# Expert weights of the last mixture: split ahead into bf16 halves, held in SBUF and addressed by a register, with blocks of 128 tokens

## The diff under test

The constant `SB` goes from 256 to 128, so there are 39 blocks of 128 rows in place of 23 of 256, and 16 base units of 128 in place of eight of 256; 12 of them stand ahead of the blocks and four behind. During the second attention, each of the 16 rounds fetches a sixteenth of all nine weight sets (128x2448 float32), ScalarE makes the high half, GpSimd the low half in two pieces, and both are stored to DRAM. The last stage loads the nine split sets (2.2 MB each) into SBUF once. TensorE reads the offset of a block's expert into a register and addresses the weights by it. The up products of a unit go to three banks of PSUM in place of six groups on four banks; the 64-row rest of the down product is stacked, so that one pass of 128 rows covers the high and the low half of it. The token rows and small tiles move into room that is free at the time.

```diff
-SB = 256
+SB = 128
 NB = (2 * TOK + E1 * (SB - 1)) // SB
+WORDS1 = W1 + (HF1 + 1) * D
+CW = (E1 + 1) * WORDS1 // NT
@@ stage_attention1, SyncE
+            def fetch(a):
+                wait(sp, low_ready, (a.t - 1) * 2)
+                sp.dma_start(whole[:, a.b, :], ins["f1_words"][:, ds(a.t * CW, CW)]).then_inc(whole_loaded[a.b], 16)
+            def store(a):
+                sp.wait_ge(low_ready, a.t * 2 + 2)
+                for hl in range(2):
+                    sp.dma_start(K.split[hl, :, ds(a.t * CW, CW)], halves[:, a.b, hl, :]).then_inc(halves_stored[a.b], 16)
@@ stage_attention1, GpSimd
             def step(a):
-                for j in range(2):
-                    folds(a, j)
+                folds(a, 0)
+                words_low(a, 0)
+                folds(a, 1)
                 scale(a, 0)
                 if has(a, 1):
                     low(a.at(1))
                 scale(a, 1)
+                pool.wait_ge(S["feat_ready"], a.t * 2 + 2)
+                words_low(a, 1)
+            def words_low(a, half):
+                cols = slice(half * CW // 2, (half + 1) * CW // 2)
+                pool.wait_ge(high_ready, a.t + 1)
+                pool.tensor_tensor(out=halves[:, a.b, 1, cols], in0=whole[:, a.b, cols], in1=halves[:, a.b, 0, cols],
+                                   op=ALU.subtract).then_inc(low_ready, 1)
@@ stage_attention1, ScalarE, end of a round
+            def words_high(a):
+                act.wait_ge(whole_loaded[a.b], a.turn * 16 + 16)
+                wait(act, halves_stored[a.b], a.turn * 32)
+                act.activation(halves[:, a.b, 0, :], whole[:, a.b, :], ACT.Copy).then_inc(high_ready, 1)
@@ stage_moe1, SyncE
-            weights.load(sp, E1, 0)
+            weights.load(sp, E1, weights.base_loaded)
+            for e in range(E1 - 2):
+                weights.load(sp, e, weights.loaded)
             sp.wait_ge(S["expert_ready"], 1)
+            weights.load(sp, E1 - 2, weights.loaded)
+            sp.wait_ge(S["sent"], 16 * 2 * NT)
+            sp.wait_ge(S["up_ps"], HU * NU)
             def fetch(n):
...
-                weights.load(sp, expert, 1 - n.b)
...
-                sp.dma_start(xr[:, n.b, :, :], slots[ds(b * SB, SB), :].rearrange("(p a) m -> p a m", a=TU)).then_inc(xr_loaded[n.b], 16)
+                sp.dma_start(xr[:, n.b, :], slots[ds(b * SB, SB), :]).then_inc(xr_loaded[n.b], 16)
+            fetch(tile(HU))
+            fetch(tile(HU + 1))
+            weights.load(sp, E1 - 1, weights.loaded)
+            blocks(sp, fetch, HU + 2)
@@ stage_moe1, GpSimd
-            over(pool, 0, NT // 2, low)
-            weights.take_low_up(pool, 0, 0, 2, 1)
-            over(pool, NT // 2, NT, low)
-            weights.take_low_down(pool, 0, 0, 2)
+            over(pool, 0, NT, low)
@@ stage_moe1, TensorE
+            def expert(n):
+                pe.reg_load(place[n.b], plan.expert[0:1, ds(n.t - HU, 1)])
+            def chosen(n):
+                at = pe.snap(place[n.b], min_val=0, max_val=(E1 - 1) * weights.SPAN)
+                return lambda c0, n: words[:, c0:c0 + (E1 - 1) * weights.SPAN + n][:, ds(at, n)]
             def down(n, ...):
-                for a in range(TU):
-                    parts = [(hh, wh, c) for hh, wh in ((0, 0), (1, 0), (0, 1)) for c in range(NH)]
+                parts = [(hh, wh, c) for hh, wh in ((0, 0), (1, 0), (0, 1)) for c in range(HF1)] + [(0, 0, HF1), (0, 1, HF1)]
             def step(n):
+                expert(n)
                 up_block(n)
                 transposes(n.at(1))
                 down_block(n.at(-1))
@@ stage_moe1, VectorE
             plan.totals(dve, chain, ps_r)
+            plan.places(dve, chain, work, ps_r)
+            plan.slots(dve, S["slot_ready"])
             gated(tile(1))
             lows(tile(1))
             take_base(tile(0))
-            plan.places(dve, chain, work, ps_r)
-            plan.slots(dve, S["slot_ready"])
```

More of the change, by code:

```diff
@@ L10 @@
+import math
 from contextlib import ExitStack
@@ L1080, with __init__ @@
 class Plan:
-    def __init__(self, nc, ctx, K):
+    def __init__(self, nc, ctx, K, weights):
         sb = lambda n, shape, dt=F32: ctx.enter_context(nc.sbuf_tensor("plan_" + n, shape, dt))
-        self.words = sb("words", [P, NT, RW])
-        self.rows = self.words[:, :, :].bitcast(BF16)
+        room = weights.b[:, (E1 - 1) * weights.SPAN:(E1 - 1) * weights.SPAN + 2 * NT * RW]
+        self.rows = room.rearrange("p (t n) -> p t n", t=NT)
+        self.words = room.bitcast(F32).rearrange("p (t n) -> p t n", t=NT)
+        self.spare, self.used = weights.b[:, (E1 - 2) * weights.SPAN:(E1 - 1) * weights.SPAN].bitcast(F32), 0
         self.slot = sb("slot", [P, 2 * NT], mybir.dt.uint32)
@@ L1099, in __init__ @@
         self.edge = sb("edge", [P, TOK // SB])
-        self.run = [sb(f"run{b}", [P, 2 * NT, E1]) for b in range(2)]
-        self.over = sb("over", [P, E1, TOK // SB])
+        self.run = [self.room([2 * NT, E1]) for b in range(2)]
+        self.over = self.room([E1, TOK // SB])
         self.ends = [sb(f"ends{b}", [P, 2 * E1]) for b in range(2)]
-        self.place = sb("place2", [P, NT, E1])
+        self.place = self.room([NT, E1])
         self.slotf = sb("slotf", [P, 2, NT])
-        self.past = sb("past", [P, NB, E1])
+        self.past = self.room([NB, E1])
         self.expertf = sb("expertf", [P, NB])
@@ L1204 @@
 class ExpertWeights:
-    UP, DOWN = W1, W1 + HF1 * D
-    WORDS = W1 + HF1 * D + D
+    WORDS, SPAN = WORDS1, 2 * WORDS1
     def __init__(self, nc, ctx, K):
[L1213 to L1254, removed]
+        self.split = K.split
@@ new lines, in __init__, with load, columns @@
+        self.b = ctx.enter_context(nc.sbuf_tensor("w1_b", [P, (E1 + 1) * self.SPAN], BF16))
+        self.base_loaded, self.loaded = K.sem("w1_base_loaded"), K.sem("w1_loaded")
+    def load(self, eng, e, sem):
+        dst = self.b[:, e * self.SPAN:(e + 1) * self.SPAN].rearrange("p (h n) -> p h n", h=2)
+        eng.dma_start(dst, self.split[:, :, e * self.WORDS:(e + 1) * self.WORDS].rearrange("h p n -> p h n")).then_inc(sem, 16)
+    def columns(self, i):
+        return [((half * HF1 + c) * P) for half in range(2) for c in (2 * i, 2 * i + 1)] if i < 2 else [4 * P, 2 * HF1 * P, (HF1 + 4) * P]
@@ L1607, in stage_attention1 @@
         S = {n: K.sem("b_" + n) for n in names}
+        whole_loaded = [K.sem(f"b_whole_loaded{b}") for b in range(2)]
+        halves_stored = [K.sem(f"b_halves_stored{b}") for b in range(2)]
+        high_ready, low_ready = K.sem("b_high_ready"), K.sem("b_low_ready")
         block = ctx.enter_context(nc.Block())
@@ L1619, in _, with step @@
                 sp.dma_start(blank[:, :, D:RW], tail[:, :, :]).then_inc(K.slots_cleared, 16)
+            def fetch(a):
[5 more added lines that the diff above has]
+                    sp.dma_start(K.split[hl, :, ds(a.t * CW, CW)], halves[:, a.b, hl, :]).then_inc(halves_stored[a.b], 16)
+            def step(a):
+                store(a)
+                fetch(a.at(2))
+            fetch(tile(0))
+            fetch(tile(1))
+            over(sp, 0, NT - 2, step)
+            store(tile(NT - 2))
+            store(tile(NT - 1))
+            for b in range(2):
+                sp.wait_ge(halves_stored[b], 32 * (NT // 2))
         THROUGH = [("f00", -1), ("f01", -1), ("f10", -1), ("f11", -1), ("y0", -2), ("y1", -2),
@@ L1982, in stage_moe1 @@
     U = TOK // SB
-    HU = 6
+    HU = 12
     N = U + NB
-    assert HU % 2 == 0
+    assert HU % 4 == 0 and SB == P
     NH = HF1 + 1
-    TU = SB // P
+    NU = 3
     QT = 4
-    wb = weights.b
-    DOWN = weights.DOWN
+    words = weights.b
     with ExitStack() as ctx:
@@ L2003, in stage_moe1 @@
[L2003 to L2006, removed]
-        hf = sb("hf", [P, 2, NH, SB])
+        hf = sb("hf", [P, 2, NH, SB])
+        early = hf[:, :, :, :].rearrange("p b c m -> p (b c m)")
+        xn, xt = (early[:, i * 2 * D:(i + 1) * 2 * D].rearrange("p (b d) -> p b d", b=2) for i in range(2))
+        xr_rows = xT[:, 0, 0, 0:4 * RW].rearrange("p (b n) -> p b n", b=2)
@@ L2010, in stage_moe1 @@
-        fetched = weights.f[:, :, :].rearrange("p s n -> p (s n)")[:, 0:2 * NT * D].rearrange("p (q k n) -> p q k n", k=2, n=QT * D)
+        fetched = weights.b[:, 0:4 * NT * D].bitcast(F32).rearrange("p (q k n) -> p q k n", k=2, n=QT * D)
         identb = sb("identb", [P, P], BF16)
[L2012 to L2015, removed]
@@ L2016, in stage_moe1 @@
-        ps_t = [x[:, :].bitcast(BF16) for x in ps_x]
-        ps_g, ps_r = ps_d[1], ps_x[1]
+        ps = lambda n: ctx.enter_context(nc.psum_tensor("g_" + n, [P, 512], F32))
+        ps_u = [[ps(f"u{b}{i}") for i in range(NU)] for b in range(2)]
+        ps_d, ps_m = ps("d"), ps("m")
+        ps_t = ps_m[:, :].bitcast(BF16)
+        ps_x = [ps_u[1][2], ps_m]
+        ps_g, ps_r = ps_d, ps_m
         outs = nc.dram_tensor("expert_outputs", (2 * TOK + NB * SB, D), F32).ap()
-        rev_set = K.sem("g_rev_set")
```

(181 more changed lines are left out.)

90 lines of the change are left out of this document (46 added, 44 removed).

## The computation

```python
# x: 2048 tokens x 256; wgu: 256 x 1408; wd: 704 x 256
def _swiglu_mlp(x, wgu, wd, inter):
    gu = x @ wgu
    a = silu(gu[:, :inter]) * gu[:, inter:]
    return a @ wd
# out = base_mlp(x) for every token
#     + for the two of 8 experts that the gate picks for a token:
#       gate weight * expert_mlp(x)
```

## The kernel as it stood

| what | value |
|---|---|
| median of three runs | 1680.97 us (1679.31 to 1681.28) |
| profiled execution, own time / span | 1681.01 us / 1679.3 us |
| second attention, about 800 to 1215 us | TensorE busy 362.17, VectorE 318.53, ScalarE 155.33, GpSimd 195.53 us |
| gate of the last mixture, 1215 to 1262 us | TensorE 31.91, GpSimd 20.15 us; granted clock 0.54 |
| first six base units, 1262 to 1349 us | TensorE 78.22, GpSimd 43.36 us; granted clock 0.95 |
| blocks, 1349 to 1652 us | TensorE 302.48, GpSimd 256.45, ScalarE 194.29, VectorE 141.51 us; granted clock 1.00; 188 GB/s |
| end, 1652 to 1680 us | TensorE 17.17 us, then DMA and VectorE |
| GpSimd low half of a weight set's first part, L1246, 128x2816 | 5,528 ns each, 24 times |
| ScalarE high half, L1231, 128x1408 | 1,366 ns each, 48 times |
| scatter of token rows, L2093 | 32 indirect DMAs by GpSimd, 1,055 ns each |

### One profiled run, no edit

How to read it: one execution, slowest core, us unless ns; L and a number is a source line. 1 busy time by engine, 2 the same in 40 slices (tenths; PEclk the granted TensorE clock), 3 DMA queues, 4 the chain that set the end, 5 groups by cost and what they waited for, 6 DMA issues and landing times. The chain is left out here.

```text
span 1679.3 us, 29291 instructions
## 1 busy us (share of the span) xinstructions
PE 1404.3 (84%) x9863; PEld 1091.5 (65%) x9863; DVE 1124.6 (67%) x2316; ACT 782.3 (47%) x1431; POOL 766.3 (46%) x429
## 2 busy tenths in 40 slices
PE   3998898957776876766888888888768999999997
PEld 2887787846665543443666766676756677777775
DVE  7999992756664478976787777778536364444445
ACT  3566665533332155652343434343253366666661
POOL 0000000243331069973535455454242779999980
PEclk9999999979996998887999999999859999999999
DMA  4334330000000222516000000000011355665534
GB/s 203 109 142 150 129 134 0 1 1 1 0 0 18 86 81 89 167 59 118 1 1 1 0 0 0 0 0 1 1 52 60 132 209 193 220 222 199 196 137 163
DMA packets 53477, 137.61 MB, mean 82 GB/s; under 512 B 13569, under 2 KB 38497, under 8 KB 47265
## 3 DMA queue, kind: packets, MB, share of 16 engines
q1 hardware_dynamic: 49664, 126.45, 21.9%
q0 software_dynamic: 3744, 10.29, 1.7%
HBM read 118.15 MB, written 18.58 MB: 81 GB/s over the span
## 5 line engine op out<-in xcount | busy, mean ns | idle before, releaser
L1652 POOL TENSOR_TENSOR b_fold<-b_feat 128x1024 f32<-128x1024 f32 x32 | 75.2, 2349 | 218.1 <-ACT b_feat L1692 218.1
L2156 PE MATMUL g_u<-g_xg,w_b 128*128 128x256 bf16 x1518 | 171.5, 274 | 1.7 <-POOL w_b L1246 1.2
L2168 PE MATMUL g_d<-w_b,g_hb 128*128 128x256 bf16 x1116 | 162.5, 275 | 0.0
L2156 PEld LDWEIGHTS g_u<-g_xg,w_b 128*128 128x128 bf16 x1518 | 147.3, 98 | 22.3 <-POOL w_b L1246 1.3
L447 PE MATMUL ps_mean<-x,diag 128*128 128x256 f32 x512 | 118.3, 390 | 46.1 <-ACT diag L406 46.1
L2332 DVE TENSOR_TENSOR g_hf<-g_silu,g_u 128x256 f32<-128x256 f32 x186 | 75.8, 420 | 119.4 <-ACT g_silu L2273 119.0
L1766 PE MATMUL b_ps_f<-wb,b_xb 128*128 128x512 bf16 x576 | 139.5, 389 | 14.2 <-POOL b_xb L1664 11.9
L447 PEld LDWEIGHTS ps_mean<-x,diag 128*128 128x128 f32 x512 | 98.8, 195 | 64.8 <-ACT diag L406 45.9
L1706 ACT ACTIVATE b_fT<-b_ps_t 128x512 f32<-128x512 f32 x128 | 69.3, 592 | 145.9 <-PE b_ps_t L1777 145.9
L1408 POOL TENSOR_TENSOR h<-h,e_rnd 128x512 f32<-128x512 f32 x64 | 133.2, 2117 | 8.5 <-ACT e_rnd L1464 8.5
L2168 PEld LDWEIGHTS g_d<-w_b,g_hb 128*128 128x128 bf16 x1116 | 94.5, 97 | 64.4 <-issue 39.1
(11 more groups left out here) (262 smaller groups left out, 3254.4 us busy)
## 6 DMA issues: line engine op xcount, KB each, us to landing
w_f<-in_f_up SPq DMA_DIRECT2D x24, 1408.0 KB
x<-in_x SPq DMA_DIRECT2D x16, 2048.0 KB, 7.6
w_f<-in_f_down SPq DMA_DIRECT2D x24, 640.0 KB
e_grow<-gates SPq DMA_DIRECT2D x8, 1024.0 KB, 4.7
g_xr<-slots SPq DMA_DIRECT2D x23, 260.0 KB, 7.5
slots<-zero SPq DMA_DIRECT2D x1, 5888.0 KB, 22.6
w_f<-expert_outputs SPq DMA_DIRECT2D x8, 512.0 KB, 6.9
e_wu_f<-in_f_up SPq DMA_DIRECT2D x8, 352.0 KB, 5.3
```

Source lines behind the costliest of these rows:

```text
L1652: pool.tensor_tensor(out=fold[:, j, :, :], in0=f[:, :, 0:half], in1=f[:, :, half:F1], op=ALU.add).then_inc(S["folded"], 1)
L2156: last = pe.matmul(ps_u[bank][:, half * SB:(half + 1) * SB], wb[:, slot, wh, w0:w0 + P], x(xh, kc), start=(i == 0), stop=(i == len(parts) ...
L2168: last = pe.matmul(ps_d[n.b][:, a * D:(a + 1) * D], hb[0:w, n.b, hh, c, a * P:(a + 1) * P], wb[0:w, slot, wh, w0:w0 + D], start=(i == 0), ...
```

## On the chip

Slower: a run takes 3.4% more time than it did.

The kernel became slower: 1737.11 us median of four runs (1735.08 to 1739.83) against 1681.12 us, a ratio of 1.0336 with a 95% interval of 1.0319 to 1.0354. The forecast was 1619 us. The profiled execution took 1737.56 us, its span is 1735.8 us, 56.5 us more than before.

What follows compares the result with a forecast made beforehand. TensorE bounded the blocks before; after the change, 5.80 us of TensorE work with VectorE close gave a 6.3 us round. 1681 - 49 (blocks) - 13 (head) = about 1619 us, range 1590 to 1680.

Steps and rivals of the forecast that it cites:

- A block of 128 rows takes 66 x 56 ns for up, 4 x 56 for transposes and 17 x 111 for down, 5.80 us in all.: TensorE's work per block after the change, taken from matmul times in the kernel before: 5.80 us.
- Stacking the 64-row rest: In the blocks' down product: stacking removes the 64-row weight loads' waits of 210 ns each, 39.1 us over 186.
- The strongest way to slower: In the blocks: register addresses and loads hold TensorE to 8.5 us per block, total 1703 us; slower had chance 0.13.
- VectorE's turn limits the round to 6.3 us.: In the blocks: VectorE's work is about 4.3 us per block plus waiting for ScalarE's high half, so a 6.3 us round.
- The second attention doesn't grow.: GpSimd's two pieces, about 2.4 us each, fit idle times of 4.31 and 9.37 us; ScalarE's 2.4 us fits a gap.
- The head gets shorter by 13 us, and the end stays at 28.: Ahead of the blocks: no base-weight split in the gate (about 5 us), base units 67 us where 74; end unchanged.
- the forecast's own mark: The end of the first block's round, at 1357.2 us in the kernel before, from which the blocks' time was counted.
- in place of -49: Blocks to the last down: 294 us before, 245 after by 38 rounds of 6.3 and one of 5.6, saving 49 us.

## Afterwards

### Why the prediction was wrong

The main cause of the slowdown is that TensorE's queue has to work out 44 weight addresses from a register in each block's up product (and 12 in its down). These instructions start 124 ns apart, so 56 of them take 6.9 us, more than the 5.76 us that TensorE's own work takes. With the addresses and the register load left out (each block then uses one of two fixed weight sets), and all else as changed, the kernel took 1629.7 us in place of 1737.1; with nearly all the loads left out alone it took 1722.6, so the addresses cost 92.9 us and the loads 14.6. With 22 more addresses in each up it took 1846.4 us, with 22 fewer (the low halves of the weights left out there) 1634.4. The second cause is a wait of 27.9 us at the start of the second attention: moving two DMA issues ahead gave 24.3 us back. With both taken away the kernel took 1600.3 us, 81 us under the kernel before; that kernel leaves the choice of the expert out, so it shows what the two costs are and is no kernel to use.

Point by point:

- *A block of 128 rows takes 66 x 56 ns for up, 4 x 56 for transposes and 17 x 111 for down, 5.80 us in all.* This was right for matmuls at fixed addresses: the base units took 3.69 us for up (55.9 ns each) and 1.86 for down (109 ns each), and blocks at fixed addresses had rounds of 5.76. Stacking the 64-row rest did remove the waits of 64-row weight loads (109 ns per down matmul in place of 141). The step that failed is that these prices, read from rows with fixed addresses, were carried to blocks whose weights are addressed by a register. There up took 5.83 us and a round 8.70.
- *The strongest way to slower: TensorE's issue can't keep 56 ns once every address comes from a register, at 8.5 us per block.* This came true almost to the number (8.70), but no row stood behind the 8.5, so the nearness is in part luck, and it had a chance of 13%. It could have had a price: in the trace before, base units in a loop take their token address from a register, and TensorE's queue shows 16 address instructions there, four in each of four units:

```profile
L2156 PEldq FUSED_REGOPS  x16: 46/46/46, 1286.1 to 1324.1; - x16
```

By the 46 ns of their record, the separate addresses of a block (44 + 12) would take 2.6 us of queue time and look harmless. But no two of those 16 start less than 124 ns apart, and seven of the twelve gaps within a unit are 124 to 134 ns. At that spacing the 56 addresses take 6.9 us, above the round of 5.8.

- *VectorE's turn limits the round to 6.3 us.* Wrong, if harmless: with fixed addresses TensorE was busy for 200.00 of 200 us, and VectorE for 123.85, which is 3.57 us per round where 4.3 were summed.
- *The second attention doesn't grow.* Right for the rounds: GpSimd's two pieces took 2.61 and 2.53 us inside its idle times, and rounds take about 27.05 and 27.14 us by turns in both kernels. Wrong for the stage, which grew by 25 us. The step that failed looked at the steady round alone and not at the first one: the first fetch stood in SyncE's queue behind the clearing of the token rows (19.1 us to landing) and the rows' numbers (10.89 us to issue), and ScalarE's new work stood ahead of its first token copy.
- *The head gets shorter by 13 us, and the end stays at 28.* The head gave 10.1 us, counted to the end of the first block's up, and 15.6 to the forecast's own mark, so this was near. The end took 31.9: three small base units run behind the last block, and VectorE adds up the experts' outputs, eight operations of 1.22 us, only after them (from 1722.16 us, 18.2 us after the last block's down; before, 13.1 us after it). This was read from the traces, not tried.

Measured terms against the forecast ones, with the blocks counted from the end of the first block's up: blocks +36.5 in place of -49, second attention +25 in place of 0, head -10 in place of -13, end +4 in place of 0. The forecast's own mark, the end of the first block's round, lies 5.5 us later in the kernel before (1357.2 us); by it the blocks gave +42.0 and the head -15.6, with the same sum.

The Trainium skill, "TensorE: Matmul & The Clock Gate", section "Back-to-back issue gap", gives about 81 ns per 128-column matmul for a sustained stream of weight loads and matmuls; by that up would take 66 x 81 ns = 5.3 us whatever the addresses, an estimate from that page. The measurement decides otherwise: with fixed addresses it was 55.9 ns, each matmul with its own weight load, over 38 rounds. Section "Wait — 56ns, not 53.3ns?" of the same page gives 55.6 ns, and the trace agrees with its 55.9.

What stays open: why address instructions that the trace records with 46 ns start 124 ns apart. The runs show the spacing, the price and the limit, not what the queue does in between.

### What to carry to other kernels

Before operands are addressed by a register, count the separate addresses in a round: here a round with 66 up matmuls hid 22 in up and 12 in down, and each one more cost about 125 ns. Price an address by the spacing at which such instructions start, not by the duration in their record, and compare the sum with the time that the matmuls need. A price per instruction, read where the operands have fixed addresses, does not carry over to the same instruction with register addresses. And where work is slotted into the idle time of a steady round, look at the first round by itself: what stands ahead of its first transfer in the queue, and who waits behind it.

### What the runs showed of the hardware

- On TensorE's queue an address from a register is an instruction of 46 ns in the trace, but they start 124 ns apart, and once the queue is the bound, each one lengthens the round by 125 to 128 ns (22 to 44 to 66 addresses: 5.96, 8.70, 11.52 us).
- Up to that limit they are nearly hidden: 22 addresses in up, 12 in down and a register load of about 300 ns added 0.2 us to a round of 5.76.
- The busy share hid it: TensorE read 94% busy at a granted clock of 1.00 while it started a third fewer matmuls than it could.
